# Wide attentions: the order of division and key sums on VectorE, and the order and the engines of the sums at the entry

### Which function is being tuned?

```python
def _cross_attention(q_in, kv_in, wq, bq, wk, bk, wv, bv, wo, bo, bias_k, bias_v):
    qh = (q_in @ wq + bq).reshape(b, q_len, H, K)      # H = 16, K = 128
    kh = (kv_in @ wk + bk).reshape(b, t, H, K)
    vh = (kv_in @ wv + bv).reshape(b, t, H, K)
    kh = jnp.concatenate([kh, jnp.broadcast_to(bias_k, (b, 1, H, K))], axis=1)
    vh = jnp.concatenate([vh, jnp.broadcast_to(bias_v, (b, 1, H, K))], axis=1)
    logits = jnp.einsum('bqhk,bthk->bhqt', qh, kh) / scale
    weights = jax.nn.softmax(logits, axis=-1)
    ctx = jnp.einsum('bhqt,bthk->bqhk', weights, vh).reshape(b, q_len, H * K)
    return ctx @ wo + bo
...
h = _layer_norm(x, ln1_scale, ln1_offset)
x = res + _cross_attention(h, xf_1, wq1, ...)
```

### What does the change do?

In `step` of VectorE, the division of the second head's exponentials, `normalise(a, 1)`, now stands before the key sums `last_sums("k", m, O0)` instead of behind them; this holds for all 64 steps. The rest acts at the entry alone (t = -3 to -1). The context is loaded before the tokens. VectorE makes the sums of the value weights first, then the tile sums of the first context, then the variances, and later the sums of the normalised tokens; the tile sums and the token sums were GpSimd's. GpSimd makes the sums of the first weights and of the context first, and clears its buffers after that. TensorE transposes the first tokens ahead of two of the value products, into banks O0 and O1 instead of R0 and R1, and ScalarE scales them from there before it copies the fifth value product. The correction of the learned value (`gaps(0)`) moves from step -3 to step -1.

```diff
 # SyncE
                 if t == -3:
+                    context(0)
                     tokens(0)
-                    context(0)
 # GpSimd: its memsets leave the place ahead of step
             def step(t, i, j):
                 if t == -3:
-                    tile_sums(0)
+                    nc.gpsimd.memset(minus_half[:], -0.5).then_inc(set_up, 1)
+                    nc.gpsimd.memset(one[:], 1.0).then_inc(set_up, 1)
+                    weight_sums(0)
+                    pool.wait_ge(set_up, 2)
+                    context_sums(0)
                     inverse_deviations(0)
-                    context_sums(0)
+                    nc.gpsimd.memset(value_gap[:], 0.0).then_inc(set_up, 1)
...
                 if there(m):
                     learned_key(m)
-                if t == -2:
-                    hidden_sums(0)
-                if new_weights(t + 3):
+                if t > -3 and new_weights(t + 3):
                     weight_sums(t + 3)
 # ScalarE
-                for c, ps in enumerate((R0, R1)):
+                for c, ps in enumerate((R0, R1) if i else (O0, O1)):
...
                     first_copies("v", g, R0)
-                    value_copies(g)
                 if t == -3:
                     scaled(0)
+                if there(g):
+                    value_copies(g)
 # VectorE
+            def first_tile_sums():
+                raw, sums = c_raw[0].rearrange("f c (r b t) -> f c r b t", r=2, t=P), c_tile[0]
+                a11, a12, a21, a22 = raw[:, 0, :, 0], raw[:, 1, :, 0], raw[:, 0, :, 1], raw[:, 1, :, 1]
+                dve.wait_ge(c_loaded[0], 16)
+                links.mark(nc.vector.tensor_tensor(sums[:, 0], a21, a22, ALU.add))
+                nc.vector.tensor_tensor(sums[:, 2], a11, a21, ALU.subtract)
+                links.wait(0)
+                links.mark(nc.vector.tensor_tensor(sums[:, 1], sums[:, 0], a11, ALU.subtract))
+                links.wait(0)
+                nc.vector.tensor_tensor(sums[:, 3], a12, sums[:, 1], ALU.subtract).then_inc(first_tiles_ready, 1)
+
+            def first_hidden_sums():
+                raw, sums = hidden[0], h_half[0]
...
+                dve.wait_ge(hT_ready, DC)
...
                 if t == -3:
+                    value_weight_sums(0)
+                    first_tile_sums()
                     variances(0)
-                    dve.wait_ge(set_up, 3)
+                if t == -2:
+                    first_hidden_sums()
+                if t == -1:
+                    dve.wait_ge(set_up, 7)
                     gaps(0)
...
                 if t == -3:
-                    value_weight_sums(0)
                     normalised(0)
...
+                if there(a):
+                    normalise(a, 1)
                 if there(m):
                     last_sums("k", m, O0)
-                if there(a):
-                    normalise(a, 1)
                 if there(g):
                     first_sums("v", g, R1)
 # TensorE
+                if t == -3:
+                    tokens_transposed(0)
                 if there(g):
                     value_fifth(g)
                     two_products("v", g, (3, 4), R1)
-                if t == -3:
-                    tokens_transposed(0)
```

More of the change, by code:

```diff
@@ L1245, in wide_attentions @@
         tiles_ready, halves_ready = sem("tiles_ready"), sem("halves_ready")
+        first_tiles_ready, first_h_ready = sem("first_tiles_ready"), sem("first_h_ready")
         weights_ready, value_weights_ready = sem("weights_ready"), sem("value_weights_ready")
@@ L1477, in residual @@
                 tensor(res[:], res[:], row[f"l2_bo{of(i) + 1}"].unsqueeze(1).to_broadcast([P, 4, DIM]), ALU.add).then_inc(res_ready, 1)
[L1479 to L1487, removed]
             def step(t, i, j):
@@ L1491, in step @@
                 if t == -3:
-                    tile_sums(0)
-                    inverse_deviations(0)
-                    context_sums(0)
+                    nc.gpsimd.memset(minus_half[:], -0.5).then_inc(set_up, 1)
[3 more added lines that the diff above has]
+                    context_sums(0)
+                    inverse_deviations(0)
+                    nc.gpsimd.memset(value_gap[:], 0.0).then_inc(set_up, 1)
+                    for a_out in range(2):
+                        nc.gpsimd.memset(gap_out[a_out][:], 0.0).then_inc(set_up, 1)
+                    nc.gpsimd.memset(learned, 0.0).then_inc(set_up, 1)
+                    pool.wait_ge(set_up, 6)
+                    nc.gpsimd.memset(learned[:, :, ONES:P:32], 1.0).then_inc(set_up, 1)
+                    pool.wait_ge(set_up, 7)
                 if there(m):
                     learned_key(m)
-                if t == -2:
-                    hidden_sums(0)
-                if new_weights(t + 3):
+                if t > -3 and new_weights(t + 3):
                     weight_sums(t + 3)
@@ L1685, in value_weight_sums @@
                 nc.vector.tensor_tensor(t4, b21, t2, ALU.subtract).then_inc(value_weights_ready, 1)
+            def first_tile_sums():
[10 more added lines that the diff above has]
+                raw, sums = hidden[0], h_half[0]
+                b11, b12, b21, b22 = raw[:, 0, halves[0]], raw[:, 0, halves[1]], raw[:, 1, halves[0]], raw[:, 1, halves[1]]
+                dve.wait_ge(hT_ready, DC)
+                links.mark(nc.vector.tensor_tensor(sums[:, 0], b12, b11, ALU.subtract))
+                nc.vector.tensor_tensor(b12, b22, b12, ALU.subtract)
+                links.wait(0)
+                links.mark(nc.vector.tensor_tensor(sums[:, 1], b22, sums[:, 0], ALU.subtract))
+                links.wait(0)
+                nc.vector.tensor_tensor(sums[:, 2], b21, sums[:, 1], ALU.subtract).then_inc(first_h_ready, 1)
             def variances(i):
@@ L1761, in step @@
                 if t == -1:
-                    dve.wait_ge(set_up, 7)
                     dve.wait_ge(folded_in_psum, 1)
@@ L1820, in two_products @@
                     if x == "v":
-                        pe.wait_ge(tiles_ready, i + 1)
+                        pe.wait_ge(*((tiles_ready, i) if i else (first_tiles_ready, 1)))
                         pe.wait_ge(value_weights_ready, min(of(i) * QUADS + p // 2 + 1, QUADS * (of(i) + 1)))
@@ L1827, in two_products @@
                         else:
-                            pe.wait_ge(h_ready, i + 1)
+                            pe.wait_ge(*((h_ready, i) if i else (first_h_ready, 1)))
                 takes(ps, f"{x}{pair[0]}{pair[1]}", g)
```

### Where does the old version spend its time?

How to read it: one execution, slowest core, us unless ns; L and a number is a source line. 1 busy time by engine, 2 the same in 40 slices (tenths; PEclk the granted TensorE clock), 3 DMA queues, 4 the chain that set the end, 5 groups by cost and what they waited for, 6 DMA issues and landing times. The chain is left out here.

```text
span 2244.9 us, 47874 instructions
## 1 busy us (share of the span) xinstructions
PE 2053.2 (91%) x19010; PEld 1701.2 (76%) x19010; DVE 1373.6 (61%) x2958; ACT 932.4 (42%) x2620; POOL 817.5 (36%) x1243
## 2 busy tenths in 40 slices
PE   7799899999996999999999999999999789898985
PEld 6688788778875778888888878888888666676653
DVE  6877868577653544545545554544544338887786
ACT  2344445445631433434434334344343345344432
POOL 1110111010104664545546574554644333333341
PEclk8999999999998999999999999999999999999997
DMA  7010001020002001000032100000001300000000
GB/s 252 4 31 17 23 11 27 26 100 11 11 6 94 2 7 34 1 20 20 9 94 65 62 2 20 20 20 20 2 24 36 75 25 1 10 15 5 6 5 10
DMA packets 65691, 68.54 MB, mean 31 GB/s; under 512 B 16128, under 2 KB 61248, under 8 KB 64576
## 3 DMA queue, kind: packets, MB, share of 16 engines
q1 hardware_dynamic: 65472, 65.49, 9.3%
HBM read 54.99 MB, written 10.49 MB: 29 GB/s over the span
## 5 line engine op out<-in xcount | busy, mean ns | idle before, releaser
L1897 PE MATMUL l2a_ps_y<-l_wo,l2a_oT 128*128 128x256 f32 x1024 | 245.4, 383 | 2.4 <-ACT l2a_oT L1535 2.4
L1897 PEld LDWEIGHTS l2a_ps_y<-l_wo,l2a_oT 128*128 128x128 f32 x1024 | 191.4, 192 | 26.5 <-ACT l2a_oT L1535 2.7
L1559 ACT ACTIVATE l2a_fifth_v<-l2a_ps_r 128x256 f32<-128x256 f32 x64 | 24.6, 384 | 323.4 <-PE l2a_ps_r L1789 323.4
L1564 ACT ACTIVATE l2a_exps<-l2a_ps_s,l2a_shift 128x65 f32<-128x65 f32 x512 | 156.4, 327 | 0.0
L1535 ACT ACTIVATE l2a_oT<-l2a_ps_o 128x512 f32<-128x512 f32 x128 | 69.6, 596 | 189.5 <-PE l2a_ps_o L1882 189.5
L1789 PE MATMUL l2a_ps_o<-l2a_hidden,shared 128*128 128x256 f32 x512 | 133.2, 383 | 2.6 <-POOL l2a_h_half L1386 2.0
L1668 DVE SCALAR_TENSOR_TENSOR l2a_kT<-l2a_ps_o,cols,l2a_second_sum_k 128x256 f32<-128x256 f32 x64 | 31.0, 484 | 165.1 <-PE l2a_ps_o L1789 160.3
L1666 DVE TENSOR_TENSOR l2a_v<-l2a_ps_r,l2a_second_sum_v 128x256 f32<-128x256 f32 x64 | 27.2, 425 | 142.4 <-POOL l2a_second_sum_v L1386 142.4
L1564 ACT ACTIVATION_READ_ACCUMULATOR l2a_exps<-l2a_ps_s,l2a_shift 128x1 f32 x512 | 112.2, 219 | 0.0
L1789 PE MATMUL l2a_ps_r<-shared,late 128*128 128x256 f32 x384 | 96.6, 388 | 13.9 <-DVE l_fourth_sums L1685 13.7
L1789 PEld LDWEIGHTS l2a_ps_o<-l2a_hidden,shared 128*128 128x128 f32 x512 | 96.6, 192 | 16.7 <-issue 2.8
(11 more groups left out here) (315 smaller groups left out, 5560.9 us busy)
## 6 DMA issues: line engine op xcount, KB each, us to landing
f_c_tile<-in_ctx SPq DMA_DIRECT2D x16, 256.0 KB, 3.2
between<-f_final SPq DMA_DIRECT2D x16, 256.0 KB, 2.1
inside<-l2a_res SPq DMA_DIRECT2D x8, 512.0 KB, 3.6
f_x_tile<-in_x SPq DMA_DIRECT2D x8, 256.0 KB, 5.9
shared<-in_l_w SPq DMA_DIRECT2D x2, 1024.0 KB, 10.9
l_mlp_w<-in_l_mlp_w SPq DMA_DIRECT2D x2, 1024.0 KB, 10.5
shared<-in_l_wv SPq DMA_DIRECT2D x1, 2048.0 KB, 15.9
f_x_tile<-between SPq DMA_DIRECT2D x8, 256.0 KB, 2.7
```

The lines of the kernel that those rows point to most:

```text
L1559: nc.scalar.activation(fifth["v"][:], R0[:, halves[0]], ACT.Copy).then_inc(copied["v"], 1)
L1564: last = nc.scalar.activation(exps[e][:, m, :], score_bank[e][:, m * KEYS:(m + 1) * KEYS], ACT.Exp, bias=shift[e][:, m:m + 1], scale=scale ...
L1897: nc.tensor.matmul(y_bank[r][:, u * DIM:(u + 1) * DIM], oT[u][:, r, h], wo[:, 2 * p + h, :], start=(p == 0 and h == 0 and u == 0), stop=Fa ...
```

### What were the times without the change?

| | |
|---|---|
| median of 3 runs | 2244.7 us (2243.95 to 2247.66) |
| the profiled execution's own time | 2246.72 us |
| its span in the profile | 2244.9 us |
| mean granted TensorE clock | 0.969 of full speed |
| TensorE matmuls (PE) busy | 2053.2 us, 91% |
| TensorE weight loads (PEld) busy | 1701.2 us, 76% |
| VectorE (DVE) busy | 1373.6 us, 61% |
| ScalarE (ACT) busy | 932.4 us, 42% |
| GpSimd (POOL) busy | 817.5 us, 36% |

### Did it help?

Run time went down by 2.6%.

The kernel after takes 2187.67 us (median of 4 runs, 2181.29 to 2188.77) against 2244.45 us before (4 runs); the ratio is 0.9738, with a 95% interval of 0.9717 to 0.9759.

What follows compares the result with a forecast made beforehand. The prediction took TensorE as the limit in the wide attentions. From 2244.7 us it subtracted 39.5 for the loop's waits and 2.5 for the entry, giving 2202.7; it predicted 2203 us, range 2195 to 2217.

Steps and rivals of the forecast that it cites:

- this mechanism: Wide attentions' steady steps: dividing the second head before the key sums removes TensorE's wait before transposing probabilities, 0.65 us each.
- the key sums would not be held: Steady steps: the division fits VectorE's idle time, so keys arriving at 1021.30 still find VectorE free.
- under a microsecond: Steady step: probabilities ready under a microsecond after the second head's exponentials end at 1019.96, with a division of 0.42 us.
- 64 steps at 0.65 us: Wide attentions' loop: the wait before the transposes vanishes in all 64 steps, 42 us, counted as 38 to 41.
- a small gap might stay: Loop steps: a small issue gap may remain, one reason to count 38 to 41 us instead of 42.
- steps with a layer normalisation might gain less: Loop steps carrying a layer normalisation are less clean, one reason to count 38 to 41 us instead of 42.
- the 2.5 us counted for the entry: Entry: gain kept from the 2 to 3.5 us at the start, after part of it is lost again.
- 2 to 3.5 us at the first product: Entry: value weights' sums move ahead on VectorE, shortening TensorE's 13.66 us wait at the start by 2 to 3.5 us.
- Part of the gain was lost again: Entry: variances come later on VectorE and gaps move into a later step, leaving 2.5 us of 2 to 3.5.
- The feared opposite: Loop: late second-head exponentials hold VectorE and key sums; scores wait 0.42 us more per step, 27 us, 2272 us; slower 0.03.

### Why was the prediction right in direction and wrong in size?

**The main cause of the outcome is the earlier division.** TensorE is what each step of the wide attentions waits for, and its one regular gap was that VectorE divided the second head's exponentials after it had added the keys, though it had stood idle before those sums. With only the division moved ahead of the key sums, and nothing else of the change, the kernel took 2190.55 us against 2241.88 us; an ordinary step fell from 16.14 to 15.33 us and the loop, from the first to the last transposed probabilities, from 1039.50 to 984.19 us, the same as with the whole change (984.17 us). The forecast named this mechanism, and it also said rightly that the key sums would not be held: in 59 of the 64 steps after the change VectorE still stands 0.18 to 0.19 us ahead of them, until their bank is full. The margin was thinner than the forecast had it. The 2.64 us for which VectorE idled before the key sums had begun ahead of the exponentials' end, and 1.34 us of them were left after it; and the probabilities were ready 1.16 us after the exponentials, not under a microsecond, since the division took 0.92 us in its new place instead of 0.42.

**What failed is one term of the sum: what a wait costs.** The forecast took 64 steps at 0.65 us, the idle time that the rows of the matmuls show before the transposes, and cut these 42 us to 39.5, since a small gap might stay and steps with a layer normalisation might gain less; neither happened. In the profiles the division was worth 56 us: 55.3 in the loop and 0.9 ahead of it. In whole runs the division alone gained 51.3 us, with an interval of 49 to 57; the whole change gained 56.8 us in its own runs, with an interval of 54 to 64. Two parts were missing.

The larger one is 0.22 us per wait. A step without the wait was 0.81 us shorter where the row showed 0.59 us of idle time. The runs with other waits lie on the same line: with the division between the two key sums the row showed 0.43 us and the step cost 0.65 us more than without a wait; with it behind the last query sums, 1.98 us and 2.19 us. The 0.22 us can be read in the rows, before:

```profile
1021.53 0.59 PE L1789 MATMUL l2a_ps_o<-l2a_h_half,shared 128*128 128x256 f32 x2
...
1022.71 0.65 PE L1864 MATMUL l2a_ps_s<-ident,l2a_probs 128*128 128x128 f32 x4 [0.59 <-DVE l2a_probs L1625]
```

and after:

```profile
1014.31 0.59 PE L1814 MATMUL l2a_ps_o<-l2a_h_half,shared 128*128 128x256 f32 x2
...
1014.74 0.60 PE L1889 MATMUL l2a_ps_s<-ident,l2a_probs 128*128 128x128 f32 x4
```

Two matmuls of 256 columns are drawn 0.59 us long, but in an unbroken stream the next one starts 0.43 us after their start, 0.16 us before their drawn end; a wait loses these 0.16 us as well as the idle time that is drawn behind that end. The four transposes behind a wait are drawn at 0.65 us instead of 0.60 and take the remaining 0.05 us. The row of the weight loads was nearer: it showed 0.99 us of idle time, about 0.18 us more than the step lost. 64 x 0.81 is 51.8 us; this alone, with the 2.5 us counted for the entry, would have given a forecast of about 2190 us.

That a matmul's last columns leave the array while the next one is already streaming, so that only a matmul with nothing behind it shows its full length, is what the Trainium skill says in "TensorE: Matmul & The Clock Gate", section "Step-by-step: what each phase is for". The trace agrees in the spacing: matmuls of 256 columns are drawn at 0.38 us each, and in a stream they start 0.22 us apart; how long the last columns take is not shown by any run here. That the drawn end is an estimate and not observed stands in the Trainium skill, "Perfetto Trace Analysis", section "Tensor Engine Instruction (MATMUL, LD_WEIGHTS)"; here it is the reason to take the price from the starts.

The smaller part lies in four steps, two in each attention, that gained 1.8 to 2.7 us instead of 0.81, 5.8 us together above the ordinary gain. Of these, 2.8 us are idle time that the row did show: one wait in each attention was 2.00 us long instead of 0.59, and the mean of 0.65 us has it in it. The other 3 us, which the forecast had not, came behind these two waits. (A few steps at either end of the loop, with less in them, gain less than 0.81 us.) The timeline of the kernel before, in the first of them:

```profile
787.43 0.48 DVE L1668 SCALAR_TENSOR_TENSOR l2a_kT<-l2a_ps_o,cols,l2a_second_sum_k 128x256 f32<-128x256 f32 x1 [1.59 <-POOL l2a_second_sum_k L1386]
...
788.36 0.61 DVE L1625 TENSOR_TENSOR l2a_probs<-l2a_exps,l2a_inv_sum 128x256 f32<-128x256 f32 x1
...
789.02 0.82 PE L1864 MATMUL l2a_ps_s<-ident,l2a_probs 128*128 128x128 f32 x4 [2.00 <-DVE l2a_probs L1625]
...
789.63 3.45 PE L1897 MATMUL l2a_ps_y<-l_wo,l2a_oT 128*128 128x256 f32 x8
```

and of the kernel after, in the same step:

```profile
777.63 0.97 DVE L1625 TENSOR_TENSOR l2a_probs<-l2a_exps,l2a_inv_sum 128x256 f32<-128x256 f32 x1
...
779.15 1.89 PE L1922 MATMUL l2a_ps_y<-l_wo,l2a_oT 128*128 128x256 f32 x8
...
779.28 0.48 DVE L1668 SCALAR_TENSOR_TENSOR l2a_kT<-l2a_ps_o,cols,l2a_second_sum_k 128x256 f32<-128x256 f32 x1 [0.69 <-POOL l2a_second_sum_k L1387]
```

Before, the key sums stood for a late sum of GpSimd (1.59 us) with the division behind them, TensorE stood 2.00 us, and the next eight matmuls took 3.45 us instead of 1.89; in the second attention they took 3.51, so that each wait cost some 1.6 us behind it. After, the division no longer stands behind GpSimd. The windows of these stretches, and of the first query products at the entry (the first line of each), show the granted clock as PEclk; before:

```profile
core 0: us, PE busy (x) PEld busy (x) DVE busy (x) ACT busy (x) POOL busy (x), PEclk, DMA share, GB/s
717.60:721.30 3.70, 3.62 (x9) 2.99 (x10) 1.90 (x3) 0.75 (x2) 3.62 (x5) 0.54 0.22 75
789.40:792.60 3.20, 3.20 (x10) 2.57 (x9) 1.55 (x4) 0.00 (x0) 1.04 (x3) 0.50 0.00 0
1321.70:1324.90 3.20, 3.20 (x10) 2.57 (x9) 1.48 (x4) 0.00 (x0) 0.97 (x3) 0.52 0.00 0
```

and after:

```profile
713.20:715.80 2.60, 2.53 (x12) 2.27 (x13) 2.57 (x6) 0.75 (x2) 1.39 (x2) 1.00 0.02 6
779.00:780.70 1.70, 1.70 (x11) 1.52 (x10) 1.42 (x5) 0.00 (x0) 1.70 (x4) 1.00 0.00 0
1282.60:1284.30 1.70, 1.70 (x11) 1.52 (x10) 1.47 (x5) 0.00 (x0) 1.70 (x4) 1.00 0.00 0
```

Before, TensorE ran at 1.2 GHz behind both long waits; after, at 2.4 GHz. The forecast had averaged these waits into its 0.65 us and did not see what came behind them. That the standing took the clock down is inferred from the order of events and not shown. With the division put behind the last query sums, TensorE stood 1.98 us in nearly every step, and the clock fell in 26 of the 63 intervals between transposes: that supports it, and shows that the fall does not follow each time.

**The entry was judged about right, in part by luck, and hardly matters.** The forecast counted 2 to 3.5 us at the first product, as the value weights' sums on VectorE move ahead and the tile sums of the context take their place, and kept 2.5 of them. The first product did come 2.71 us sooner after the stage's begin (6.89 us instead of 9.60), from two errors that nearly cancel: the tile sums began 3.8 us after the stage's begin, where the forecast had 4.3 to 5.3, and took 3.0 us instead of 2. Part of the gain was lost again, as the forecast expected: with the entry's part alone, the first query product came 1.98 us sooner (20.34 us after the stage's begin instead of 22.32). What brought the gain back up was not in the forecast. The first six query products took 1.53 us at a granted clock of 1.00, where they had taken 2.88 us at 0.54, and the time to the first transposed probabilities fell by 3.7 us. In whole runs the entry alone cannot be told from nothing (ratio 0.9992, interval 0.9982 to 1.0003).

**The feared opposite did not occur.** The forecast's way to slower was that late exponentials would hold VectorE and the key sums behind it. In a steady step of the kernel after, the exponentials end at 1012.74 us and the division at 1013.90, and the keys arrive at 1014.08.

### What carries over to other kernels?

When TensorE is the limit, read the price of a recurring wait from the spacing of its instructions' starts, in a step with the wait and in one without: the idle time in the rows of matmuls was 0.21 to 0.22 us too small for each wait, at all three lengths measured here (0.43, 0.59 and 1.98 us). An operation that others wait for should not stand, on an engine that works in order, behind one that needs something later; here VectorE had idled 1.34 us with the data for the division at hand. Look at the longest wait of a row apart from the mean, and at the granted clock behind it.

### What was not expected of the hardware?

The division got slower where it went. The median of the second head's 64 divisions was 0.42 us in the kernel before and is 0.92 us in the kernel after; in a steady step at 1012.98 us it took 0.92 us, while GpSimd's sum beside it took 0.91 us instead of 0.72. VectorE's busy time rose by 36 us, 29 of them in the divisions, off the critical path. The Trainium skill ("SBUF — State Buffer", section "SBUF: two separate sides") has VectorE and GpSimd share one pair of ports, which an operation of VectorE with two inputs in SBUF, or one of GpSimd, holds to its end while the other stands. The trace agrees in that both got longer where they overlap, but not in the amount. Another sum of GpSimd had begun just before the division:

```profile
1012.89 0.73 POOL L1387 TENSOR_TENSOR l2a_second_sum_q<-l2a_second_sum_q,l2a_fifth_q 128x256 f32<-128x256 f32 x1
```

It is drawn to 1013.62 us, and the division to 1013.90, 0.28 us later: as the rows are drawn, too soon to have stood until then and to have taken its 0.42 us after that. No run here took GpSimd's sums away to show the cause.

In six profiles the wide attentions began between 687.77 and 695.35 us, in the same order of the same instructions before them, and the time from the last transposes to the end went from 465.6 to 469.5 us. The spread of the starts, 7.6 us, is larger than the 3.7 us of the entry, which is enough to hide that gain in whole runs while it shows in the timeline.
